# One decoder layer on one core: loading and adding the expert output arrays at the end

### What is the reference?

```
B, S, H = (2, 512, 256)
I = 128
E_R, E_Z = (32, 8)
K = 6
...
zero_w = w_full[:, E_R:].sum(axis=-1, keepdims=True)
out0 = x * zero_w
routed_w = w_full[:, :E_R].T

def body(out, xs):
    Wgu, Wd, we = xs
    gate, up = jnp.split(x @ Wgu.T, 2, axis=-1)
    y = jax.nn.silu(gate) * up @ Wd.T
    return (out + we[:, None] * y, None)
out, _ = jax.lax.scan(body, out0, (gate_up_proj[:E_R], down_proj, routed_w))
...
x = x + _L0_attn_ref(_layernorm(x, axis=-1), ...)
x = x + _L0_xattn_ref(_layernorm(x, axis=-1), ctx_1024, ...)
x = x + _L0_ffn_ref(_layernorm(x, axis=-1), ...)
```

### Which lines change?

The three lanes are loaded one by one, in the order in which their last tiles (101, 102, 103: lanes 2, 0, 1) land. The first two come as four loads of 512 KB, one per batch; the last as eight loads of 256 KB. VectorE makes all additions straight into the tokens: four of 128 x 1024 for each of the first two lanes, eight of 128 x 512 for the last. TensorE has no part in the sums. Each of the eight chunks is stored by its own DMA of 256 KB. SyncE now waits by itself for the last copy of the gate and up weights (`gu_ready`) before it loads over them.

```diff
--- before.py
+++ after.py
@@ -1758,8 +1758,8 @@
     SLOTS_FROM = PLAIN + 12
     SLOT_LOAD_AT = [SLOTS_FROM + 9 * n // 5 for n in range(len(SLOT_LOADS))]
     SLOT_ADD_AT = [t - 2 for t in SLOT_LOAD_AT]
-    SUMS_PE = [1, 4]
-    SUM_ORDER = [0, 2, 1, 3, 5, 4, 6, 7]
+    LAST_TILES = range(N_TILES - LANES, N_TILES)
+    SLOT_LOADS_EACH = len(SLOT_LOADS) // SLOT_RING
 
     with ExitStack() as ctx:
         def sb(name, shape, dt=F32):
@@ -1882,7 +1882,6 @@
         y_sent = [sem(f"y_sent{i}") for i in range(SCATTERS)]
         parts_in = [sem(f"parts_in{i}") for i in range(SUM_LOADS)]
         out_ready = sem("out_ready")
-        sum_psum = sem("sum_psum")
         out_done = sem("out_done")
 
         meta = packed[:, :, D:].rearrange("p t (a k) -> p t a k", k=TOP_K)
@@ -1892,8 +1891,11 @@
             return chunk.rearrange("p t d -> p (t d)")
 
         def part(c, lane, n=1):
-            at = (c * LANES + lane) * CHUNK * D
+            at = lane * TILES * D + c * CHUNK * D
             return w_all[:, at:at + n * CHUNK * D]
+
+        def batch_tokens(b):
+            return (own_x[:] if b == LAST else acc[:, TT * b:TT * (b + 1), :]).rearrange("p t d -> p (t d)")
 
         def load_weights(sp, lo, hi):
             at, n = lo * KD * 2 * INTER, (hi - lo) * KD * 2 * INTER
@@ -1903,8 +1905,11 @@
             load_weights(sp, 0, FIRST_WEIGHTS // 2)
             load_weights(sp, FIRST_WEIGHTS // 2, FIRST_WEIGHTS)
 
-        def parts_landed(eng, c):
-            eng.wait_ge(parts_in[c], 16 * (LANES + len(SLOT_LOADS[c::SLOT_RING] if c < SLOT_RING else ())))
+        def batch_landed(eng, n, b):
+            eng.wait_ge(parts_in[n * B + b], 16 * (1 + (SLOT_LOADS_EACH if n == 0 else 0)))
+
+        def chunk_landed(eng, c):
+            eng.wait_ge(parts_in[c], 16 * (2 + (SLOT_LOADS_EACH if c < B else 0)))
 
         slot_rows = slots[SLOT_ROWS:, :].rearrange("(k p t) d -> p k (t d)", k=TOP_K, p=P)
 
@@ -1946,18 +1951,25 @@
                     sp.wait_ge(own_ready, t - X_RING + 1)
                 at = sp.value_load(steer[0:1, t:t + 1], min_val=1, max_val=IDLE)
                 sp.dma_start(xs[:, t % X_RING, :], rows[bass.ds(at, P), :]).then_inc(xs_in[t % X_RING], 16)
-            for i in range(SCATTERS):
-                sp.wait_ge(y_sent[i], 16 * (N_TILES // SCATTERS))
+            sp.wait_ge(gu_ready, N_TILES)
+            for n, t in enumerate(LAST_TILES):
+                lane = t % LANES
+                tile_landed(sp, t)
+                if n < LANES - 1:
+                    for b in range(B):
+                        sp.dma_start(part(2 * b, lane, 2), lane_rows(lane)[:, TT * b * D:TT * (b + 1) * D]
+                                     ).then_inc(parts_in[n * B + b], 16)
+                else:
+                    for c in range(TILES // CHUNK):
+                        batch_landed(sp, c // B, c % B)
+                        sp.dma_start(part(c, lane), lane_rows(lane)[:, c * CHUNK * D:(c + 1) * CHUNK * D]
+                                     ).then_inc(parts_in[c], 16)
+            out_v = out.rearrange("b (t p) d -> p (b t) d", p=P)
             for c in range(TILES // CHUNK):
-                for lane in range(LANES):
-                    sp.dma_start(part(c, lane), lane_rows(lane)[:, c * CHUNK * D:(c + 1) * CHUNK * D]
-                                 ).then_inc(parts_in[c], 16)
-            out_v = out.rearrange("b (t p) d -> p (b t) d", p=P)
-            for b in range(B):
-                sp.wait_ge(out_ready, 1 + max(SUM_ORDER.index(c) for c in range(TT * (b + 1) // CHUNK)))
-                sp.dma_start(out_v[:, TT * b:TT * (b + 1), :],
-                             own_x[:] if b == LAST else acc[:, TT * b:TT * (b + 1), :]).then_inc(out_done, 16)
-            sp.wait_ge(out_done, 16 * B)
+                sp.wait_ge(out_ready, c + 1)
+                sp.dma_start(out_v[:, CHUNK * c:CHUNK * (c + 1), :],
+                             tokens(c).rearrange("p (t d) -> p t d", d=D)).then_inc(out_done, 16)
+            sp.wait_ge(out_done, 16 * TILES // CHUNK)
 
         def more_consts(pool):
             chain = Chain(pool, pool_chain)
@@ -2157,15 +2169,6 @@
                 if t >= 2:
                     back(t - 2, chosen[t - 2])
 
-            for n, c in enumerate(SUMS_PE):
-                parts_landed(pe, c)
-                if n >= 2:
-                    pe.wait_ge(out_ready, SUM_ORDER.index(SUMS_PE[n - 2]) + 1)
-                for lane in range(LANES):
-                    last = pe.matmul(banks[:, n % 2, 0:CHUNK * D], ident[:], part(c, lane),
-                                     start=(lane == 0), stop=(lane == LANES - 1))
-                last.then_inc(sum_psum, 1)
-
         def run_scalar(act):
             act.wait_ge(early_psum, 1)
             act.activation(counts[:], banks[:, 2, 0:E_ROUTED], ACT.Copy).then_inc(early_out, 1)
@@ -2369,17 +2372,15 @@
                                                 scalar=zero_w[:, t:t + 1], in1=own_x[:, t, :],
                                                 op0=ALU.mult, op1=ALU.add)
             chain.then_wait(last)
-            for c in SUM_ORDER:
-                if c in SUMS_PE:
-                    n = SUMS_PE.index(c)
-                    dve.wait_ge(sum_psum, n + 1)
-                    dve.tensor_tensor(tokens(c), banks[:, n % 2, 0:CHUNK * D], tokens(c), ALU.add
-                                      ).then_inc(out_ready, 1)
-                    continue
-                parts_landed(dve, c)
-                chain.then_wait(dve.tensor_tensor(part(c, 0), part(c, 0), part(c, 1), ALU.add))
-                chain.then_wait(dve.tensor_tensor(tokens(c), tokens(c), part(c, 2), ALU.add))
-                dve.tensor_tensor(tokens(c), tokens(c), part(c, 0), ALU.add).then_inc(out_ready, 1)
+            for n, t in enumerate(LAST_TILES[:-1]):
+                for b in range(B):
+                    batch_landed(dve, n, b)
+                    last = dve.tensor_tensor(batch_tokens(b), batch_tokens(b), part(2 * b, t % LANES, 2), ALU.add)
+                chain.then_wait(last)
+            for c in range(TILES // CHUNK):
+                chunk_landed(dve, c)
+                dve.tensor_tensor(tokens(c), tokens(c), part(c, LAST_TILES[-1] % LANES), ALU.add
+                                  ).then_inc(out_ready, 1)
 
         return Programs(run_sync, run_gpsimd, run_tensor, run_scalar, run_vector), first_weights, more_consts
 
```

### What does the profiler show before the change?

The page is one execution under the profiler, slowest core; times in us unless marked ns, Lnnn a source line. Parts: engine busy times, 40 slices in busy tenths (PEclk is TensorE's granted clock), DMA queues, the critical chain, the costliest instruction groups (busy, mean ns, idle before and its releaser), DMA issues.

```text
span 1374.7 us, 27881 instructions
## 1 busy us (share of the span) xinstructions
PE 1218.7 (89%) x8682; PEld 739.5 (54%) x8682; DVE 736.4 (54%) x2398; ACT 872.8 (63%) x1693; POOL 740.5 (54%) x814
## 2 busy tenths in 40 slices
PE   6999999999999876999999999999998498997772
PEld 4676776776676554433343334333224488986650
DVE  6675566567546566461245125525632465657873
ACT  5656456546546336679877986799896176765540
POOL 1776567557556403455055405533656577766771
PEclk9999999999999998999999999999999699999995
DMA  7976578667545421010011001011634566689988
GB/s 240 352 234 230 175 235 275 230 229 260 201 148 194 150 79 32 17 33 17 2 49 32 16 2 49 2 33 47 248 128 167 204 197 182 210 220 236 267 169 259
DMA packets 165940, 208.04 MB, mean 151 GB/s; under 512 B 13184, under 2 KB 147344, under 8 KB 165152
## 3 DMA queue, kind: packets, MB, share of 16 engines
q1 hardware_dynamic: 149664, 175.95, 39.1%
q0 software_dynamic: 16128, 30.26, 8.5%
HBM read 77.30 MB, written 128.86 MB: 150 GB/s over the span
## 4 chain that ended last, share of the span: by engine, by line
PE 56%; ACT 12%; issue 10%; DVE 8%; POOL 6%; DMA 5%; SPq 1%; ACTq 0%; POOLq 0%; DVEq 0%
PE sa_pf L354 11%; ACT xa_probs L1396 8%; PE xa_banks L1235 7%; PE xa_banks L1250 5%; PE sa_ps L403 5%; PE sa_po L429 5%; PE xa_banks L1118 5%; PE sa_ptr L414 5%; PE sa_pf L387 4%; PE mo_banks L2134 3%; DMA mo_xs<-rows 3%; POOL rows L1040 2%; PE mo_banks L2143 1%; PE mo_banks L2122 1%; POOL parts L2050 1%
## 5 line engine op out<-in xcount | busy, mean ns | idle before, releaser
L1396 ACT ACTIVATE xa_probs<-xa_banks 128x1024 f32<-128x1024 f32 (+1 forms) x416 | 401.9, 1045 | 81.6 <-PE xa_banks L1235 80.6
L341 POOL TENSOR_SCALAR sa_probs<-sa_probs,sa_recip 128x128 f32<-128x128 f32 (+3 forms) x256 | 275.4, 1089 | 176.0 <-DVE sa_recip L592 175.8
L472 ACT ACTIVATE sa_probs<-sa_probs,sa_neg_max 128x128 f32<-128x128 f32 (+3 forms) x256 | 141.9, 555 | 148.2 <-DVE sa_neg_max L529 148.1
L1250 PE MATMUL xa_banks<-xa_probs,xa_v_one 128*17 128x512 f32 (+1 forms) x1664 | 218.7, 598 | 6.9 <-ACT xa_q_aug L1342 4.6
L1235 PE MATMUL xa_banks<-xa_q_aug,xa_k_aug 32*128 32x512 f32 (+1 forms) x1664 | 152.8, 440 | 13.0 <-issue 2.9
L2134 PE MATMUL mo_banks<-mo_xs_t,mo_gu 128*128 128x128 f32 x1024 | 137.8, 278 | 3.9 <-DVE mo_hidden_t L2335 3.8
L529 DVE CUSTOM_DVE_ANT_0 sa_probs<-sa_ps,sa_toeplitz 128x128 f32<-128x128 f32 (+3 forms) x256 | 115.5, 487 | 38.2 <-PE sa_ps L403 35.3
L2191 ACT ACTIVATE mo_gu<-mo_w_all 128x512 f32 x128 | 80.7, 630 | 76.8 <-issue 48.9
L2134 PEld LDWEIGHTS mo_banks<-mo_xs_t,mo_gu 128*128 128x128 f32 x1024 | 126.3, 194 | 5.7 <-ACT mo_xs_t L2184 4.3
L589 DVE COPY sa_pt<-sa_ptr 128x128 f32<-128x128 f32 (+3 forms) x128 | 62.8, 490 | 104.0 <-PE sa_ptr L414 103.9
L1235 PEld LDWEIGHTS xa_banks<-xa_q_aug,xa_k_aug 32*128 32x128 f32 (+1 forms) x1664 | 61.3, 179 | 105.8 <-ACT xa_probs L1396 73.5
(11 more groups left out here) (332 smaller groups left out, 2324.4 us busy)
## 6 DMA issues: line engine op xcount, KB each, us to landing
rows<-sa_blank SPq DMA_DIRECT2D x128, 548.0 KB, 3.5
mo_xs<-rows SPq DMA_DIRECT2D x128, 137.0 KB
slots<-sa_blank SPq DMA_DIRECT2D x48, 256.0 KB, 3.9
mo_slot_part<-slots SPq DMA_DIRECT2D x24, 512.0 KB, 6.0
parts<-sa_blank SPq DMA_DIRECT2D x51, 128.0 KB, 4.0
xa_raw<-in_ctx_t SPq DMA_DIRECT2D x24, 256.0 KB, 2.8
mo_w_all<-parts SPq DMA_DIRECT2D x24, 256.0 KB, 6.5
mo_w_all<-in_gate_up_p SPq DMA_DIRECT2D x2, 2816.0 KB, 16.6
```

Of the source, the lines that this page charges most:

```text
L341: pool.tensor_scalar(probs[:, t % SLOTS, 0:w], probs[:, t % SLOTS, 0:w], recip[:, col:col + 1], None, ALU.mult).then_inc(probs_ready, 1)
L472: act.activation(probs[:, t % SLOTS, 0:w], probs[:, t % SLOTS, 0:w], ACT.Exp, bias=neg_max[:, i:i + 1], scale=-1.0, accum_out=sums[:, i:i ...
L1250: last = pe.matmul(banks[32 * i:32 * i + XD + 1, 6 + group % 2, :], v_one[b % 2][0:m, c, 4 * g + i, :], probs[0:m, (2 * j + i // 2) % RING ...
L1396: act.activation(probs[0:m, n % RING, :, :], banks[0:m, 2 * (n % 3):2 * (n % 3) + 2, :], ACT.Exp).then_inc(probs_ready, 1)
```

### How fast was the old version?

| | before |
|---|---|
| median of 3 runs, us | 1378.0 (1373.89 to 1378.31) |
| the profiled execution, us | 1376.49 |
| its span, us | 1374.7 |
| mean granted TensorE clock | 0.972 |
| last scatter issued, us from the span's start | 1344.43 |
| first lane load issued | 1348.22 |
| last store issued | 1371.43 |

### What was expected?

DMA was taken to set the end: from 1344.4 us, 22 us of transfers, about 2 us slow start and 1 us first packets give 1369.5 to 1370 us, about 5 us under 1374.7 us; predicted 1373.0 us, range 1368.0 to 1378.0 us.

### Faster or slower?

New time over old: 0.9974, so close to no change.

| | before | after |
|---|---|---|
| median, us (6 runs each) | 1378.12 (1373.89 to 1379.21) | 1373.55 (1372.34 to 1375.38) |
| ratio to before, 95% interval | | 0.9974 [0.9962, 0.9987] |
| the profiled execution, us | 1376.49 | 1375.38 |
| its span, us | 1374.7 | 1373.6 |
| last scatter issued, us | 1344.43 | 1346.71 |

The change makes the kernel faster by 0.26% by the estimated ratio, which is 3.6 us; the interval goes from 0.13% to 0.38%. The two medians lie 4.6 us apart (their quotient is 0.9967), so the size of the gain is known only roughly, the interval being 1.8 to 5.2 us.

A forecast was written before the change was run, and what follows sets the result against it.

The forecast's parts named there:

- Faster by over 0.3%: Outcome class for the whole kernel's time against before, given a chance of 0.6.
- the next class: Outcome class of a time within 0.3% of before, given a chance of 0.33.
- The early start is the gain, about 5 us: Behind the last tiles: lane loads start about 3.8 us earlier; about 5 us saved against 1374.7 us, nothing much beyond.
- The DMA sets the end: At the end, stores queue behind loads; 8.39 MB and the last scatters at 390 GB/s take 22 us.
- A slow start near 215 GB/s remains: At the start of the lane loads, the DMA's slow start near 215 GB/s costs about 2 us.
- the slow start and the first packets: Terms of the DMA's bound after 1344.4 us: about 2 us for the slow start, 1 us to the first packets.
- Contention with the last scatters, the strongest way to the other side: Early 512 KB loads delay scatters of the last two tiles several us; last lane finishes late, 1382 us; no separate chance.
- VectorE's 16.6 us of additions: Adding lanes into the tokens: double-size additions, together 24 chunk additions of 0.69 us, against 20 before.
- TensorE's detour: In the lane sums: 18 additions, TensorE's part and the dependent waits between them go; no separate size given.
- the small stores: At the end: stores no longer wait in 512 KB lumps but queue behind loads; 3 us for a smaller last store.

### Why was the prediction right, and what in it was not?

A lane is one of the three arrays in DRAM to which GpSimd's last scatters add the tiles' rows; after the last scatter all three are loaded and added to the tokens. The main cause of the measured gain is that these loads start earlier, beside the last scatters, and that each lane is added as it comes: the first load was issued 0.14 us after the last scatter instead of 3.79 us, 3.65 us sooner. From that load to the end nothing was won, 26.8 us after against 26.5 us before. So the tail, from the last scatter's issue to the end, went from 30.3 to 26.9 us, and the median from 1378.12 to 1373.55 us. Two things hide in the unchanged stretch. With the loads held back until the last scatter had landed, and all else as after, it took only 24.5 us, 2.0 us less than before; started early, beside the scatters, the same loads and stores took 2.2 us longer.

- **The time and the direction.** 1373.0 us was forecast, with 1368.0 to 1378.0 us; measured were 1373.55 us and a ratio of 0.9974 [0.9962, 0.9987]. "Faster by over 0.3%" had the largest chance, 0.6; the measured 0.26% falls into the next class, though the interval reaches into both. That the median came so close is in part luck: the ratio gives 3.6 us where the forecast had 5 us, and the tail 3.4 us.
- **The early start is the gain, about 5 us.** This term of the sum was mis-sized. The forecast had 3.8 us of earlier start and a stretch from the first load to the end of 25 to 25.6 us, about 1 us shorter than the 26.5 us before. The start moved by 3.65 us, as forecast; the stretch took 26.8 us. What the early start is worth by itself, with the rest of the change in place, is less: with it alone taken back, the tail grew by only 1.5 us (26.9 to 28.4 us) and the ratio went to 0.9983 [0.9971, 0.9994], which overlaps that of the kernel after. The early loads share the DMA with the last scatters. In the first 9.8 us after the first load it moved 2.90 MB with scatters among it (2.66 to 2.81 MB in three kernels that differ from it elsewhere), against 3.10 MB when the same loads came behind the scatters. The final stores then ran at 354 to 367 GB/s, against 378 to 388 GB/s with the late start; with the first lane's additions left out they ran at 360 to 383 GB/s. That second effect I can only report; its cause was not tried.
- **The DMA sets the end.** Right for the kernel after, as far as was tested: the DMA was busy without a break over 22 us (share 1.01), and without four of the loads the tail fell by 1.9 us, and no further, because then the DMA ran dry while it waited for the last scatter. Leaving out the first lane's additions changed nothing (0.9965, tail 26.6 us), but VectorE still added for 10 us without a gap from the second lane's arrival on, and no run shortened that. In the kernel before the two were abreast: there VectorE added without a gap over the last 9.6 us before the last store. With the new additions, but late loads of 256 KB, the kernel took as long as before (1.0000), so less adding alone brought nothing.
- **A slow start near 215 GB/s remains.** The size was about right for the kernel after, and the kind was not. Against 390 GB/s, the 2.90 MB of the first 9.8 us are 2.4 us lost, where the sum had 3 us for the slow start and the first packets. But the loss lies in the first 2.8 us (99 to 141 GB/s, with scatters among the loads), and the stretch near 215 GB/s did not come back. Where the loads come behind the last scatter their size decides: with loads of 512 KB, 4 KB a row, 3.10 to 3.11 MB were moved in the first 9.8 us in two kernels, with loads of 256 KB, 2 KB a row, 2.63 to 2.86 MB in four, whether the arrays were read in turn or one by one. The tail with small late loads was 1.2 us longer than with large ones (29.6 against 28.4 us; ratio 1.0000). With early loads no such difference shows: 2.86 MB with small ones, 2.66 to 2.90 MB with large ones. What in the DMA makes the small loads slow at first was not found: later both kinds ran at about 380 GB/s and more.
- **Contention with the last scatters, the strongest way to the other side.** The mechanism was there and the price was not. With loads beside it the last scatter took 9.5 us to land, where it had taken 3.7 us. The second lane's loads covered that time, so it cost little; with them left out, the DMA ran empty before the scatter had landed. The Trainium skill, page "DMA: Bandwidth & Descriptors", section "Queues, rings and completion order", says that each DMA engine goes round the queues that have work and takes a whole packet from one before it turns to the next. The trace agrees in so far as a scatter waits longer beside a queue full of loads; it does not show the single turns.
- **VectorE's 16.6 us of additions.** They took 14.8 us (1.23 us for 128 x 1024, 0.62 us in a row of 128 x 512).
- **TensorE's detour, and the small stores.** Taken from the kernel before alone, TensorE's part was worth nothing (0.9998), and so were the chunk stores (1.0002); putting the large stores back into the kernel after gave 0.9965. The forecast gave neither more than a fraction of a microsecond.

By tails of single profiles the 3.4 us divide into about 1.5 us for the early start, 1.2 us for the larger loads as long as they come late, and 0.7 us that goes with adding lane by lane, which is within the scatter of single profiles. The division depends on the order in which the parts are taken away, since the early loads with small size and the new additions were not run. By the timed ratios 1.0000, 0.9983 and 0.9974 the two shares are 0.17% for the larger loads and 0.09% for the early start; the intervals of neighbours overlap, so which of the two is larger is not settled. What is settled is that the early start needs additions that take each lane as it comes: early loads with the old additions made the kernel slower (1.0031), as the first addition came 15.6 us after the first load. Large loads with the old additions brought nothing (1.0008), but there TensorE's second sum ran at half the clock and kept VectorE waiting for 2.5 us, so that run does not price the loads.

### What carries over to other kernels?

Where transfers set the end of a kernel, look at their rate slice by slice: with loads that come behind the last scatter, loads of twice the size moved 0.4 MB more in the first 9.8 us, and the tail was 1.2 us shorter. A transfer that starts earlier is worth less than its head start if it runs beside the work it had waited for: 3.65 us of start became 1.5 us of tail. And ask what sets the moment at which the tail can begin: eight more tiles scattered without addition in DRAM (0.96 us of GpSimd each instead of 1.60 us) took a further 0.42%, to 1368.20 us, where the whole change to the sums took 0.26%. And a change to the loads can slow an engine that works on them: with larger loads in the kernel before, TensorE's second sum came after 3.1 us without work and took 5.49 us at a granted clock of 0.50, instead of 2.84 us at 1.00.

### What did the runs show of the hardware?

- Loads issued beside indirect scatters with addition stretched the last scatter's landing from 3.7 us to between 8.8 and 10.1 us, over six kernels with three lanes.
- Loads of 128 rows of 2 KB behind the last scatter moved 2.63 to 2.86 MB in the first 9.8 us of a burst, and of 4 KB 3.10 to 3.11 MB; after that both ran at about 380 GB/s and more. With scatters beside them both moved 2.66 to 2.90 MB, scatters included.
- With two scatters in flight instead of three, GpSimd's waits for landings over 56 scatters grew from 13.5 to 35.7 us, though a scatter keeps it busy for 1.6 us and one with nothing beside it landed in 3.7 us.
- The same six matmuls of TensorE took 2.84 us at a granted clock of 1.00 (2.4 GHz), after 0.7 us of idling behind six others, and 5.49 us at 0.50 (1.2 GHz), after 3.1 us of idling.
